# Two selection sets, four one-hot sets and quadruple pairs in a one-core graph layer

### Which function is being tuned?

```python
def gnn(xn, src, dst, w, W_self, W_nb, bias):          # 6250 nodes, 200000 edges, D = 256
    gathered = (xn @ W_nb)[src] * w[:, None]
    return xn @ W_self + segment_sum(gathered, dst) + bias

def mix(xn):                                           # 8 heads of 64, instance norm on k and v
    q, k, v = heads(xn @ w_qkv.T)
    dots = einsum("hnd,hne->hde", norm(k), norm(v))
    return merge(einsum("hnd,hde->hne", q, dots) / N) @ w_out.T + b_out

xn = layernorm(x)
x = x + gnn(xn, src, dst, edge_weight, ...) + mix(xn)
x = x + top2_of_8_experts(layernorm(x))                # 256 -> 1024 -> 256, relu
```

### What was edited?

S gets two sets (`SETS`), L and R four, one for each window of a turn. Two windows share one PSUM tile and are evicted together (`open_pair`, `close_pair`). A pair's sum is added two pairs behind, ahead of the selections of its iteration. TensorE waits for S four at a time and for a turn's L and R in two parts, and signals a pair once, behind its last matmul. A ring place is given free by VectorE, as it begins the selection of a later group, and no longer by a small matmul of TensorE. ScalarE computes its distances before it waits for the set to be free, works two windows ahead of TensorE, and squares at the head of a turn; the head sums of VectorE stand behind the second group's selection. The table of windows is read further ahead (15 words for four windows, 11 before).

```diff
@@ -32,12 +32,15 @@
 
 STAGES = ((0, 1, ((0, 8, (4,)),), 2), (1, 2, ((0, 4, (4,)), (4, 8, (2, 2))), 2), (2, HEAVY - 1, ((0, 8, (2, 2)),), 2),
           (HEAVY - 1, HEAVY, ((0, 8, (2, 2)),), 1))
+KV_STAGES = ((0, HEAVY - 1, 2), (HEAVY - 1, HEAVY, 1))
 ROUNDS_MIX = 2
 assert all(sum(gs) == RING for _, _, parts, _ in STAGES for _, _, gs in parts)
 ROUNDS_HEAVY = sum((b1 - b0) * (sum((j1 - j0) // len(gs) for j0, j1, gs in parts) + 1) for b0, b1, parts, _ in STAGES)
 KV_BLOCK = TURNS + 2
 RCOLS = TILES * WIDE
 UNROLL = 3
+SETS = 2
+assert RING % SETS == 0
 CHUNKP = 98
 CHUNKJ = ECOLS // CHUNKP
 assert CHUNKP * CHUNKJ == ECOLS
...
@@ -219,8 +222,9 @@
         key = early.take(ECOLS + UNROLL)
         nlo = early.take(ECOLS + UNROLL)
         edges = big[:, at_dst + ECOLS:early.at].rearrange("p (a c) -> p a c", a=3)
-        cur = early.take(2 * 3 * UNROLL).rearrange("p (s a c) -> p s a c", s=2, a=3)
-        S = early.take(GT, P)
+        cur = early.take(PER_TURN * 3 * UNROLL).rearrange("p (s a c) -> p s a c", s=PER_TURN, a=3)
+        S = early.take(SETS * GT, P)
+        L = early.take(PER_TURN * UNROLL, P)
         cols = early.take(2, RING * GT)
         wkv = early.take(KD, 2 * INNER)
         sq = early.take(2 * INNER)
...
@@ -354,12 +357,12 @@
                     end(b, b * per_block + at, [b * KV_BLOCK + TURNS + u for u in range(tiles)])
                 first += (b1 - b0) * per_block
 
-        def windows_of(eng, W):
-
-            words = loaded(eng, wtab[0:1, bass.ds(W * 2, 2 * PER_TURN + 3)])
+        def windows_of(eng, W, n=PER_TURN, q0=0):
+
+            words = loaded(eng, wtab[0:1, bass.ds(W * 2, 2 * n + 2 * PER_TURN - 1)])
             turns = WINDOWS * ECOLS
             begin = counts_of(eng, "begin", words[0::2], 1, turns)
-            return [(j, begin[j], within(words[2 * j + 1], 0, ECOLS), begin[j + 2]) for j in range(PER_TURN)]
+            return [((q0 + j) % PER_TURN, begin[j], within(words[2 * j + 1], 0, ECOLS), begin[j + PER_TURN]) for j in range(n)]
 
         def flat(v):
             return v.rearrange("p k n -> p (k n)")
...
@@ -689,23 +692,27 @@
         gathered = [sem(f"gathered{s}") for s in range(RING)]
         group_used, cols_ready = sem("group_used"), sem("cols_ready")
         v2, v2k, ps_free = (sem(n) for n in ("v2", "v2k", "ps_free"))
-        s_ready, s_used = ([sem(f"{n}{t}") for t in range(GT)] for n in ("s_ready", "s_used"))
+        s_ready, pair_used = [sem(f"s_ready{t}") for t in range(GT)], sem("pair_used")
         kv_w, kv_mm, kv_sq, kv_std, kvn_ready, dots_mm = (sem(n) for n in (
             "kv_w", "kv_mm", "kv_sq", "kv_std", "kvn_ready", "dots_mm"))
         biased = sem("biased")
         counts, counts_row, tables = (sem(n) for n in ("counts", "counts_row", "tables"))
-        abs_ready, cur_ready = ([sem(f"{n}{s}") for s in range(2)] for n in ("abs_ready", "cur_ready"))
+        abs_ready, cur_ready = ([sem(f"{n}{q}") for q in range(PER_TURN)] for n in ("abs_ready", "cur_ready"))
         next_lanes = sem("next_lanes")
-        lr_ready, lr_used = ([[sem(f"{n}{s}_{t}") for t in range(UNROLL)] for s in range(2)] for n in (
-            "lr_ready", "lr_used"))
+        l_ready, r_ready, lr_used = ([sem(f"{n}{q}") for q in range(PER_TURN)] for n in ("l_ready", "r_ready", "lr_used"))
         evicted, applied, apply_added = (sem(n) for n in ("evicted", "applied", "apply_added"))
         summed = [sem(f"summed{s}") for s in range(2)]
         sup_in = [sem(f"sup_in{s}") for s in range(STREAM)]
         xl_in = sup_in
         xl_past = 16 * HEAVY * (TILES // STREAM)
         sup_used = sem("sup_used")
-        part = [p[:, 0:RCOLS] for p in (psD, psE)]
-        mark = [p[:, RCOLS:RCOLS + 1] for p in (psD, psE)]
+        part = [p[:, 0:2 * RCOLS].rearrange("p (i c) -> p i c", i=2) for p in (psD, psE)]
+        mark = [p[:, 2 * RCOLS:2 * RCOLS + 1] for p in (psD, psE)]
+        A_quarters = A.rearrange("p h (i l) -> p i h l", i=PER_TURN)
+
+        def odd(v):
+            return v - (v >> 1) * 2
+
         whole = psC[1][:, 0:D]
         quarters = [range(0, 13), range(13, 25), range(25, 37), range(37, TILES)]
         masked, dwo_mm, dwo_ready, m_mm, m_ready = (sem(n) for n in (
...
@@ -795,28 +802,27 @@
                 act.wait_ge(tables, 1)
                 chunks = act.alloc_register("chunks")
 
-                def select_source(j, pb, f, end):
-                    s = j % 2
+                def select_source(q, pb, f, end):
                     act.reg_mov(chunks, f - pb * UNROLL)
                     with act.Fori(pb, end) as turn:
                         c = within(act.snap(chunks) + turn * UNROLL, 0, ECOLS)
-                        act.wait_ge(lr_used[s][0], turn)
-                        nc.scalar.activation(apart[s][:, 0, :], iota[:, :], ACT.Abs, bias=nlo[:, bass.ds(c, 1)],
-                                             scale=1.0).then_inc(abs_ready[s], 1)
-                        act.wait_ge(lr_used[s][1], turn)
-                        nc.scalar.activation(apart[s][:, 1, :], iota[:, :], ACT.Abs, bias=nlo[:, bass.ds(c + 1, 1)],
-                                             scale=1.0).then_inc(abs_ready[s], 1)
-                        act.wait_ge(abs_ready[s], turn * 2)
+                        act.wait_ge(l_ready[q], act.snap(turn * 2))
                         for t in range(UNROLL - 1):
-                            nc.scalar.activation(L[:, s * UNROLL + t, :], apart[s][:, t, :], ACT.Relu, bias=ones[:, 0:1],
-                                                 scale=-1.0).then_inc(lr_ready[s][t], 1)
-
-                def evict(b, j, W, place):
+                            nc.scalar.activation(apart[q][:, t, :], iota[:, :], ACT.Abs, bias=nlo[:, bass.ds(c + t, 1)],
+                                                 scale=1.0).then_inc(abs_ready[q], 1)
+                        for t in range(UNROLL - 1):
+                            act.wait_ge(lr_used[q], act.snap(turn * UNROLL + t))
+                            act.wait_ge(abs_ready[q], act.snap(turn * 2 + t))
+                            nc.scalar.activation(L[:, q * UNROLL + t, :], apart[q][:, t, :], ACT.Relu,
+                                                 bias=ones[:, 0:1], scale=-1.0).then_inc(l_ready[q], 1)
+
+                def evict(b, p, turn, place):
                     wait_apart(act,
-                               (summed[j % 2], (W + j) // 2 + 1),
+                               (summed[p], turn + 1),
                                (applied, b + 1))
-                    at = within(act.snap(place * WIDE + j * (TURNS * WIDE)), 0, P - WIDE)
-                    nc.scalar.activation(A[:, :, bass.ds(at, WIDE)], part[j % 2].rearrange("p (h d) -> p h d", d=WIDE),
+                    at = within(act.snap(place * WIDE), 0, TURNS * WIDE - WIDE)
+                    nc.scalar.activation(A_quarters[:, 2 * p:2 * p + 2, :, bass.ds(at, WIDE)],
+                                         part[p].rearrange("p i (h d) -> p i h d", d=WIDE),
                                          ACT.Copy).then_inc(evicted, 1)
 
                 def square(kt):
...
@@ -831,38 +837,42 @@
                     nc.scalar.activation(kvs[:, 1, :], kvs[:, 0, :], ACT.Sqrt, bias=epsc[:, :],
                                          scale=1.0 / DH).then_inc(kv_std, 1)
 
-                def body(b, turns, r):
-                    for g, j in turns:
-                        W = b * PER_BLOCK + j * PER_TURN
-                        kt = b * KV_BLOCK + j
-                        four = windows_of(act, W)
-                        select_source(*four[0])
-                        select_source(*four[1])
-                        square(kt)
-                        evict(b, 0, W, j)
+                def turn_of(b, j, more):
+                    W = b * PER_BLOCK + j * PER_TURN
+                    kt = b * KV_BLOCK + j
+                    four = windows_of(act, W + 2, PER_TURN if more else 2, 2)
+                    square(kt)
+                    select_source(*four[0])
+                    root(kt)
+                    select_source(*four[1])
+                    evict(b, 0, b * TURNS + j, j)
+                    if more:
                         select_source(*four[2])
-                        evict(b, 1, W, j)
-                        root(kt)
                         select_source(*four[3])
-                        evict(b, 2, W, j)
-                        evict(b, 3, W, j)
-
-                def end_block(b, r, tiles):
-                    for kt in tiles:
-                        square(kt)
-                        root(kt)
-
-                rounds_of(act, body, end_block)
+                    evict(b, 1, b * TURNS + j, j)
+
+                for b0, b1, tiles in KV_STAGES:
+                    with act.Fori(b0, b1) as b:
+                        for window in windows_of(act, b * PER_BLOCK, 2):
+                            select_source(*window)
+                        with act.Fori(0, TURNS - 1) as j:
```

(164 more changed lines are left out.)

### What did one profiled run look like?

How to read it: one execution, slowest core, us unless ns; L and a number is a source line. 1 busy time by engine, 2 the same in 40 slices (tenths; PEclk the granted TensorE clock), 3 DMA queues, 4 the chain that set the end, 5 groups by cost and what they waited for, 6 DMA issues and landing times. The chain is left out here.

```text
span 2503.1 us, 49772 instructions
## 1 busy us (share of the span) xinstructions
PE 2178.3 (87%) x11706; PEld 1790.6 (72%) x11707; DVE 1346.6 (54%) x3896; ACT 812.5 (32%) x2530; POOL 1496.5 (60%) x1637
## 2 busy tenths in 40 slices
PE   5578788888878888889899988858999999999998
PEld 4455666656656666666666666747999999999998
DVE  6866767646665477567657745766222222222222
ACT  3244433213342233234224300124333333333332
POOL 2267777777776677667777777111555555555554
PEclk8799999999999999999999999759999999999999
DMA  8433333553334433533553476582222222222222
GB/s 272 152 93 99 100 103 105 153 156 107 107 108 135 143 106 110 165 111 109 171 149 109 135 217 189 154 296 78 34 38 36 36 38 35 37 38 34 37 37 33
DMA packets 160174, 272.96 MB, mean 109 GB/s; under 512 B 29900, under 2 KB 115660, under 8 KB 159788
## 3 DMA queue, kind: packets, MB, share of 16 engines
q0 software_dynamic: 78480, 195.05, 29.5%
q1 hardware_dynamic: 81632, 77.16, 9.6%
HBM read 232.65 MB, written 39.45 MB: 109 GB/s over the span
## 5 line engine op out<-in xcount | busy, mean ns | idle before, releaser
L782 POOL DMA_INDIRECT big<-support_d,big x1088 | 1062.2, 976 | 394.5 <-issue 293.9
L1115 PE MATMUL psBB<-big 128*128 128x256 f32 x2176 | 520.5, 392 | 79.2 <-DVE big L945 59.8
L1115 PEld LDWEIGHTS psBB<-big 128*128 128x128 f32 x2176 | 415.1, 195 | 187.0 <-issue 128.4
L1574 POOL DMA_INDIRECT out<-accs,sidx x104 | 239.2, 2300 | 288.0 <-DVE accs L1648 242.0
L945 DVE TENSOR_SCALAR big<-big 128x128 f32<-128x128 f32 x1088 | 299.9, 364 | 50.8 <-PE psBB L1115 35.8
L968 DVE TENSOR_SCALAR R_<-big 128x196 f32<-128x196 f32 x768 | 284.3, 398 | 43.1 <-PE psD L1129 27.0
L1129 PE MATMUL psD<-R_,xn 128*128 128x196 f32 x840 | 176.6, 346 | 44.9 <-ACT xn L811 43.6
L1680 PE MATMUL psBB<-accs 128*128 128x128 f32 x1664 | 195.6, 276 | 0.0
L1680 PE MATMUL psC<-accs 128*128 128x128 f32 x1664 | 194.3, 275 | 0.0
L1680 PEld LDWEIGHTS psBB<-accs 128*128 128x128 f32 x1664 | 191.3, 193 | 0.0
L1680 PEld LDWEIGHTS psC<-accs 128*128 128x128 f32 x1664 | 190.0, 192 | 0.1
(11 more groups left out here) (303 smaller groups left out, 2760.6 us busy)
## 6 DMA issues: line engine op xcount, KB each, us to landing
big<-support_d SPq DMA_DIRECT2D x140, 128.0 KB
big<-support_d,big POOLq DMA_INDIRECT x1088
big<-w POOLq DMA_DIRECT2D x16, 1024.0 KB, 11.8
sup_s_<-support_d SPq DMA_DIRECT2D x105, 128.0 KB
big<-xnT_d SPq DMA_DIRECT2D x98, 128.0 KB
out<-accs SPq DMA_DIRECT2D x7, 896.0 KB, 4.2
accs<-x POOLq DMA_DIRECT2D x5, 896.0 KB, 10.9
xnT_d<-xT SPq DMA_DIRECT2D x25, 128.0 KB, 1.9
```

The costliest lines, as they stand in the source:

```text
L782: nc.gpsimd.indirect_dma_start(out=G[:, s, t, :], out_offset=None, in_=support_d, in_offset=bass.IndirectOffsetOnAxis(ap=idxs[:, s * GT + ...
L1115: nc.tensor.matmul(psBB[:, bank, 0:D], S[:, t, :], G[:, s, t, :], start=(t == 0), stop=(t == GT - 1)).then_inc(s_used[t], 1)
L1574: nc.gpsimd.indirect_dma_start(out=out, out_offset=bass.IndirectOffsetOnAxis(ap=sidx[:, b.s:b.s + 1], axis=0), in_=y[:, b.s, :], in_offset ...
```

### What were the times without the change?

| | |
|---|---|
| median of 3 runs | 2509.42 us |
| the profiled execution's own time | 2504.93 us |
| its span | 2503.1 us |
| TensorE matmul busy | 2178.3 us (87%) |
| VectorE busy | 1346.6 us (54%) |
| ScalarE busy | 812.5 us (32%) |
| GpSimd busy | 1496.5 us (60%) |
| L782, gathers, GpSimd | x1088, 1062.2 us busy, 976 ns each |
| L1115, pair matmuls, TensorE | x2176, 520.5 us, 392 ns each |
| L945, selections, VectorE | x1088, 299.9 us, 364 ns each |
| L968, one-hots R, VectorE | x768, 284.3 us, 398 ns each |
| L1129, window matmuls, TensorE | x840 into psD, x696 into psE, 346 ns each |
| L811, one-hots L, ScalarE | waited for before L1129 |

### What was predicted before the run?

Before 1100 us TensorE and VectorE hold each other up, with GpSimd's gathers as the floor and 81.6 us as ceiling. Relief of 60 us less about 23 us of VectorE work nets 37 us: 2472 us, range 2432 to 2516 us.

### Faster or slower?

The kernel now needs 2.6% more time.

The changed kernel took 2575.61 us, the median of ten runs (2567.34 to 2586.81), against 2510.77 us for ten runs of the kernel before: a ratio of 1.0259, 95% interval 1.0235 to 1.0283. It is 65 us slower, where a gain of 37 us had been forecast. The profiled execution's span is 2576.3 us (2503.1 us before).

The account below looks back on a forecast made before the run.

Parts of the forecast that it names:

- a gain of 37 us: Whole kernel: 60 us of relief less about 23 us of added VectorE work, giving 2472 us.
- ceiling for a gain: Gathers from 106.3 to 1576.3 us: GpSimd's 81.6 us idle for ring places is the most that can be gained.
- bound by the gathers: From 1100 to 1300 us only 1.2 us of waiting for ring places is left, so savings there are worth nothing.
- The relief: Before 1100 us: overlapping waits of TensorE and VectorE shrink, taken as 60 us on the path, not summed.
- 0.4 us against it for each of 40 turns: VectorE's added work per turn, beyond the waits dropped; with the pairs' term about 23 us of cost.
- TensorE's waits for ScalarE's one-hots: Between 200 and 1450 us, 32.8 + 26.0 us; some of the 58.8 us stays, as second rounds reuse their set.
- VectorE's 81.8 us of waiting for the squares: Between 200 and 1450 us; head sums moved behind the next selection should remove most of it.
- table words and registers: VectorE's issue-only idle before L960, 139.4 us in 107 places, estimated 1.3 us each; 15 words loaded instead of 11.
- 0.05 us of extra register work: VectorE's added register work in each of 136 pairs, beyond waits dropped; with the turns' term about 23 us.
- the lane step: VectorE's lane step moves behind the selection, in the open; counted within the about 23 us of added VectorE work.
- The strongest way to the other side: VectorE bounds before 1100 us: added issue of 54 us for pairs and 32 us for turns against 60 us relief, 2535 us.

### Why was the prediction wrong?

The main cause: VectorE adds the sum two pairs behind ahead of the eight selections that TensorE is waiting for, where it had made the selections first and added the last sum after them. Put into the kernel before, where TensorE then frees the ring place with its last pair matmul and tells VectorE with a small one, this order takes it from 2506 to 2567 us (+61 us); taken out of the changed kernel, it brings 2576 down to 2516 us (-59 us).

The change has two halves, that of the windows (one-hot sets, evictions, ScalarE's order) and that of the pairs (selection sets, order of the sum, waits in fours, release of the ring). With the windows' half alone the kernel took 2459 us, 49 us less than before. The pairs' half costs 117 us on top: 59 us for the order, 41 us more for the release of the ring once the order is right, and 16 us for the rest together.

**What the prediction had right.** It had the middle part of the kernel bounded by TensorE and VectorE, which hold each other up, with the gathers of GpSimd as a floor: GpSimd's 81.6 us of waiting for ring places was its ceiling for a gain, none of it to be had from 1100 us on. For the windows' half this came out: the gain stayed under the ceiling and lay where it was said to lie. That half alone brings the last gather 49.9 us forward and leaves 27.0 us of those waits, and 49.4 us of the gain are made up to the end of the third block. Lengths of the stretches in us, from the additions that end a block; the ends of the third and fourth are taken from the register instruction just ahead of that addition:

| stretch | before | windows' half alone | changed kernel |
|---|---|---|---|
| start to end of first block | 531.8 | 507.5 | 549.4 |
| second and third block | 541.8 | 516.7 | 542.7 |
| fourth block | 203.2 | 204.5 | 214.7 |
| fifth block | 199.5 | 195.3 | 206.3 |
| from there to the last gather | 100.0 | 102.4 | 138.0 |

The same table shows where the picture failed. A stretch in which nothing can be won can still lose: the fourth block, called bound by the gathers, took 11.5 us longer. The last stretch, which the prediction didn't look at, took 38.0 us longer, half of the 74.8 us by which the last gather came later.

**The relief.** The prediction took 60 us for the selection sets, the one-hot sets, the early distances and the moved head sums together, and set 0.4 us against it for each of 40 turns, 16 us. The rest, 44 us, is near the 49 us that the windows' half gave by itself. The second selection set has no measured part in it. In the whole change TensorE's waits for ScalarE's one-hots fell from 58.8 to 11.0 us between 200 and 1450 us, while some 26 us of waits for VectorE's one-hots came up. The step that gave VectorE's 81.8 us of waiting for the squares as mostly gone was wrong: 74.6 us are left in the changed kernel, and 63.4 us with the windows' half alone, which gained 49 us all the same. VectorE's idle time with no wait showing at the start of a turn of one-hots, which the prediction put down to table words and registers and expected to grow, fell from 139.4 to 113.9 us.

**The step that failed** is the cost of the pairs' half. The prediction counted 0.05 us of extra register work for each of 136 pairs, 7 us, and said that the lane step stands in the open. It never priced the two additions and their addresses as standing ahead of the first selection. Measured, the half costs 117 us. Three terms were missing or too small:

- The order. In the last stretch the first selection starts 2.10 us after the column copy instead of 0.39 us. The additions take 0.79 us of that, and 0.98 us is idle time before them, where VectorE's register and semaphore instructions stand. In the kernel before the additions followed the eight selections, and of the idle time before the first addition 1.3 us in all had issue as its end, against 71.5 us in the changed kernel. The price isn't that idle time, though: with the order put into the kernel before, 38.9 us of idle time in all stood before the first addition, for the same loss. What grew in both is TensorE's wait for selections before the pair matmuls, from 59.8 to 119.0 us with the order alone and to 147.6 us in the changed kernel. Measured: 59 to 61 us, where the whole pairs' half had been put at 7 us.
- The waits in fours. TensorE starts on the fourth selection instead of the first. With a wait for each the changed kernel took 30 us less. The prediction hadn't a term for it.
- The release of the ring. VectorE frees a place only as it comes to the selection two groups later. With the order as changed, giving this back to TensorE moved the time by 1 us; with the selections first, by 41 us (2516 to 2475 us). Both include the 136 small matmuls that this puts on TensorE, 22.4 us busy in all. TensorE waited 13.3 us for gathers in the changed kernel, 59.8 us once the selections came early, and 10.3 us with the release given back as well. So most of what the late release costs was hidden behind the wait for selections.

These three can't be added up: the 59 us and the 30 us were each measured with the other part left in.

The strongest way to the other side was named rightly in kind, as added issue on VectorE at 0.4 us a pair, and gave 2535 us. It got the place wrong, as a load on VectorE's total. VectorE's busy time rose by 15 us over the span (1346.6 to 1361.5 us); what counted is what stands between a sum and the selection that TensorE waits for.

**TensorE's clock is part of the loss.** The pair matmuls are as many as before and took 556.7 us instead of 520.5 us, 36 us more. Some 14 us of that is in the 12 pairs behind the fifth block. Those stretches, for the kernel before and then for the kernel after; each line is its window, its length, busy time and count of TensorE, of its weight loads, VectorE, ScalarE and GpSimd, then the granted clock, the share of the DMA engines and GB/s:

```profile
1477.00:1592.00 115.00, 95.91 (x424) 78.80 (x424) 63.24 (x196) 0.00 (x0) 77.17 (x85) 0.99 0.56 159
```

```profile
1513.00:1667.00 154.00, 107.33 (x412) 89.02 (x412) 66.88 (x204) 0.00 (x0) 80.61 (x88) 0.86 0.44 124
...
1548.00:1555.00 7.00, 6.39 (x16) 5.19 (x17) 1.44 (x6) 0.00 (x0) 5.29 (x6) 0.53 0.34 98
```

Pairs of the kernel after in that stretch:

```profile
1526.47 3.63 PE L1133 MATMUL psBB<-big 128*128 128x256 f32 x16
...
1548.61 6.63 PE L1133 MATMUL psBB<-big 128*128 128x256 f32 x16 [3.82 <-DVE big L961]
...
1587.17 3.73 PE L1133 MATMUL psBB<-big 128*128 128x256 f32 x16 [3.81 <-DVE big L961]
...
1602.47 5.32 PE L1133 MATMUL psBB<-big 128*128 128x256 f32 x16 [3.80 <-DVE big L961]
```

The pair at 1548.61 us, after TensorE had idled 3.82 us for its selections, took 6.63 us at a granted clock of 0.53, close to the lower level of 1.2 GHz. Two pairs with no wait ahead took 3.63 us each. A wait doesn't always bring this: of seven single pairs that began 3.8 us or more after TensorE fell idle for selections or gathers, six took 5.3 to 6.8 us and one 3.73 us. In the kernel before, where the waits in that stretch were 1.5 to 3.8 us, one of seven such pairs was slow. So a late selection is often paid for twice, by the wait and by a slower pair. With the windows' half alone the pair matmuls took 517.5 us; with the order alone in the kernel before, the mean over all of them rose from 392 to 412 ns. The Trainium skill, "TensorE: Matmul & The Clock Gate", What's actually happening, says that "the default state is throttled, and activity releases the throttle"; these rows agree in direction.

**What stays open.** Two selection sets, the waits in fours and the changed counters, left in with the order and the ring put back, cost 16 us against none of the pairs' half (2475 and 2459 us), and weren't taken apart in that setting. Nor does any run tell the additions' own time from their register work, or the sum two pairs behind from its place ahead of the selections, since they moved together.

### What carries over to other kernels?

When a helper engine both feeds and drains another, let it feed first: the two additions and their register work cost some 60 us of 2500 more ahead of the feeding than behind it. A second buffer didn't mend the order: the order cost 61 us with one selection set and 59 us with two. A part that is worth 1 us when it is undone alone may be worth 41 us when another part is undone with it, so after each repair look at which wait has come up in its place. And a stretch that can't gain can still lose, so a forecast has to look at every stretch that the change touches, also for its price.

### What did the runs show of the hardware?

Idle time in which no wait shows stands before the first addition of a sum when it comes ahead of the selections: 71.5 us in 105 places in the changed kernel, an estimate of 0.68 us each. In the changed kernel with only the selections put first, the same additions right behind a run of eight selections (0.27 us each) have none of it; what idle time they have ends with TensorE (57.6 us in 14 places). At the addition itself stand register instructions of 119 to 140 ns and of 40 to 52 ns; that such instructions make up the whole gap isn't shown.

Where nothing holds it back, GpSimd issues a gather of 128 rows every 1.26 us, an estimate from the median of the instruction, 957 ns, and the 0.30 us of issue before it. The median was 957 ns before, after and with the windows' half alone, and 953 ns with a wait for each selection.

The Trainium skill, "Perfetto Trace Analysis", Optimization Strategy, reads a gap that repeats through a stretch as a possible sign of too few buffers. In this case the wait for selections before the pair matmuls came 32 times before (59.8 us) and 74 times after (147.6 us), though the selections had got a second set of buffers. With a single set it went from 59.8 to 119.0 us by the order alone, and with two sets from 147.6 to 48.7 us with the order put back. Here most of the gap came from the order and not from too few buffers.
